# A two-layer vision tower: layer 0's attention loop in another order on all five engines

## The chip, the cores and the metric

One core of one Trainium2 chip runs the whole tower in one launch. The metric is the device time of that launch in microseconds (us). A core has TensorE (PE in the rows; PEld is its weight load), VectorE (DVE), ScalarE (ACT), GpSimd (POOL) and SyncE (SP, which here only issues DMAs), each with its own in-order program, and 16 DMA engines. The programs meet only through semaphores: an instruction adds to one when it is done, and `wait_ge` holds an engine's whole program until a semaphore has a value.

## What is computed

32 images are cut into 36 patches and projected to 256 features; with a class token that makes 37 tokens an image. Two layers follow, each an attention and a block with a mixture of experts. The change is in the two attentions of layer 0, called **rel** (scores with relative distances) and **causal** (masked), and in the router of its mixture. Cut to that:

```python
def rel(h):                       # layer 0, first attention; h is layer-normed
    q, k, v = heads(h @ Wq + bq), heads(h @ Wk + bk), heads(h @ Wv + bv)
    s = q @ k.T + einsum('bhld,lrd->bhlr', q, pos) + einsum('bhrd,lrd->bhlr', k, pos)
    ctx = softmax(s / sqrt(D)) @ v
    return layernorm(ctx @ Wo + bo + h) * gamma + beta
def causal(x):                    # first half of the following block
    h = layernorm(x); q, k, v = ...
    a = softmax(where(causal, q @ k.T / sqrt(D), -inf)) @ v @ Wo + bo + x
    logits = layernorm(a) @ Wr + br          # router: top 2 of 8 experts
h = concat(cls, patches(x) @ W + b)
h = h + rel(layernorm(h))
h = h + causal_and_mixture(layernorm(h))
```

## The kernel before

**Tiling.** Three images (111 tokens, `TOK`) are one group, and there are 11 groups (`GROUPS`). A group's tokens lie on 111 partitions. All is f32. The program has these stages, one after the other: layer 0's attentions, a loop over groups (0 to about 434 us of the trace); the last group's causal attention, the router's choice and the scatter of the chosen rows to DRAM (to 489); the first mixture (to about 725); layer 1's two attentions, again a loop over groups (to about 985); the second mixture and the output.

**The loop of layer 0.** `first_layer(n)` exists once for each engine and writes out that engine's order by hand. A turn n works on the rel attention of group n and on the causal attention of group m = n - 1, and already embeds group n + 1. Turns 0, 1 and 10 are written out, turns 2 to 9 are a hardware loop (`Fori`). What follows the loop does the causal attention of group 10 alone, with the router's choice beside it, and is also written out on each engine.

TensorE's turn (L697) is: the distance products (`distances`, L636, four parts, the instructions of L654), the transposition of the causal input (`transpose_in`, L549), values of rel (`project_values`, L569), queries and keys of causal (`project`, L558), its values, the scores of both (`scores`, L580), `embed` of n + 1 (L632), three halves of `hold_clock` (L542), the transposed probabilities of causal (L591), one half of `hold_clock`, its contexts (L602), one half, its transposed contexts (L613, L615), the same for rel, the output products (L622), the router's transposition (L664) and product (L671), and `project` of rel n + 1. `hold_clock` multiplies a weight matrix into a bank that nobody reads: two halves are one product of 512 columns. Another 14 halves stand in turn 0, 6 in turn 10 and 8 + 1 + 18 + 1 + 1 + 4 in what follows the loop.

VectorE's turn (L1630) is: the statistics and norm of causal's input m (`causal_pre`, waits for H of group m, which the last turn's `rel_post` wrote), `keys` (L1348) and `values` (L1358) of rel, the same for causal, `shift` (mask or distances added, row maximum, subtraction: L1371 or L1368, L1378, L1381) and `normalise` (L1388 to L1390) of causal, the same for rel with `rel_embed` of n + 1 in between, `causal_post` and `causal_norm`, and `rel_post`. ScalarE empties PSUM banks (L1003 to L1109) and does the exponentials (L1058). GpSimd does the inverse roots (L1975, L2003), the biases (L1985, L1986, L2008) and the sum of the two distance scores (`rel_sum`, L1990).

**The distance scores' way.** TensorE makes products of q and k with 73 distance vectors; ScalarE copies them to `qe` (L1092, in `sb_mid`); SP writes them to `scratch_q` and `scratch_k` in DRAM (L441) and reads them back skewed, in six pieces each (L458), to `relb` (also `sb_mid`); GpSimd adds the two, and VectorE's `shift` of rel reads the sum.

**Banks.** PSUM has eight banks. Rel has banks 0 to 3, causal 4 to 7, by role (`attention`, L190): 0 values and transposed probabilities, 1 and 2 queries, keys, scores and contexts, 3 the rest. The distances use banks 0 to 3 in pairs (`rel_banks`), each pair twice. There is one buffer of each kind (probabilities `pr`, `pT`, values `vB`, keys `kB`, ...) for each of the two attentions; `x3`, the input spread for the values, lies in `pT`.

**Links.** Where an engine reads what it has just written, it adds to a semaphore of its own and waits for it (`link`). ScalarE's queue also writes zeros over the mixture's DRAM rows, 1.3 MB a turn (`empty_slots`). In front of the loop SP loads constants; after turn 0 it loads the rest of them and the first two experts' weights, 6 MB and more.

## Time and profile before

| | us |
|---|---|
| three runs | 1132.55, 1135.63 (median), 1136.64 |
| the profiled execution | 1135.87 |
| its span, first to last instruction | 1134.0 |
| granted clock, mean of the span | 0.892 of 2.4 GHz |

| engine | busy us | share |
|---|---|---|
| TensorE | 957.5 | 84% |
| VectorE | 490.2 | 43% |
| ScalarE | 360.7 | 32% |
| GpSimd | 247.0 | 22% |

A granted clock of 1.00 is 2.4 GHz and 0.50 is 1.2 GHz; the profile shows no third level, and a number in between is a mean over a stretch. Busy time of PE includes the products that nobody reads, and a product at the lower clock is busy for longer, so a busy PE is not yet a PE that does useful work at its peak. The chain of waits that the page gives is, in layer 0, mostly "issue", so the turn has to be read from timelines.

### The profile page before, as it was taken

The page shows a single profiled execution, that of the slowest core. Times are in us where ns is not written, and L with a number is a line of the kernel's source. Part 1 is how long each engine was busy: PE and PEld are TensorE (multiplying, and loading weights), DVE is VectorE, ACT ScalarE, POOL GpSimd, SP SyncE. Part 2 cuts the span into 40 slices and gives each one's busy share as a digit, 9 for nine tenths or more (in the row PEclk, how much of TensorE's full clock was granted, in tenths as well). Part 3 has the DMA queues.
Part 4 walks back from the last instruction along what each step waited for, and adds up shares of the span by engine and source line. Part 5 has one row for each costly group of instructions (what it writes and reads, how often), then busy time and mean ns, then how long its engine had stood idle before and what let it go on. Part 6 is the DMA issues. An engine that isn't in the chain of part 4 may idle for free.

```text
span 1134.0 us, 17964 instructions
## 1 busy us (share of the span) xinstructions
PE 957.5 (84%) x6188; PEld 736.9 (65%) x6189; DVE 490.2 (43%) x1205; ACT 360.7 (32%) x841; POOL 247.0 (22%) x374
## 2 busy tenths in 40 slices
PE   6889898988898989778898979699999997889930
PEld 4567676766676766457786865478878875467720
DVE  3264556455645555400111011368686765211235
ACT  1144433343334332112222242145554642011100
POOL 1022212221222111700000000233332311700065
PEclk8899899889988888989999999699999997899975
DMA  5932323322332223213313243000000000225431
GB/s 201 297 71 57 105 68 91 79 97 75 91 79 99 61 57 112 81 39 108 108 37 112 111 176 139 25 17 9 14 10 8 5 1 1 75 93 175 150 95 51
DMA packets 74670, 92.91 MB, mean 82 GB/s; under 512 B 53160, under 2 KB 58712, under 8 KB 71844
## 3 DMA queue, kind: packets, MB, share of 16 engines
q1 hardware_dynamic: 68948, 65.87, 19.5%
q0 software_dynamic: 5376, 12.87, 3.7%
q10 hardware_dynamic: 304, 13.63, 3.2%
q8 instruction: 24, 0.39, 0.2%
q14 instruction: 18, 0.15, 0.0%
HBM read 68.76 MB, written 38.39 MB: 94 GB/s over the span
## 4 chain that ended last, share of the span: by engine, by line
PE 42%; issue 28%; DVE 11%; POOL 8%; DMA 5%; ACT 2%; SPq 1%; DVEq 1%; POOLq 1%; ACTq 0%
PE banks L797 6%; PE banks L785 6%; PE banks L837 3%; PE banks L845 3%; PE banks L558 3%; PE banks L883 3%; PE banks L602 2%; PE banks L580 2%; PE banks L622 2%; DMA sb_x_rows<-XS_dram 2%; PE banks L542 2%; PE banks L908 2%; PE banks L891 1%; PE banks L569 1%; POOL sb_mid L1990 1%
## 5 line engine op out<-in xcount | busy, mean ns | idle before, releaser
L797 PE MATMUL banks<-sb_x_T,sb_w_up 128*128 128x256 f32 (+1 forms) x448 | 101.8, 363 | 16.5 <-issue 14.5
L542 PE MATMUL banks<-sb_mats 128*128 128x512 f32 (+1 forms) x258 | 111.9, 566 | 0.0
L797 PEld LDWEIGHTS banks<-sb_x_T,sb_w_up 128*128 128x128 f32 x448 | 81.9, 203 | 31.0 <-issue 20.3
L1193 ACT ACTIVATE sb_mid<-banks,sb_b_up 128x256 f32<-128x256 f32 x112 | 52.8, 474 | 145.7 <-PE banks L797 145.7
L785 PE MATMUL banks<-sb_w_dn,sb_mid 128*128 128x256 f32 x368 | 97.1, 384 | 0.0
L1758 DVE TENSOR_SCALAR sb_x_T<-banks,sb_cols 128x256 f32<-128x256 f32 x30 | 14.9, 538 | 164.5 <-issue 153.5
L542 PEld LDWEIGHTS banks<-sb_mats 128*128 128x128 f32 x258 | 50.0, 203 | 43.7 <-issue 41.6
L785 PEld LDWEIGHTS banks<-sb_w_dn,sb_mid 128*128 128x128 f32 x368 | 67.4, 193 | 7.5
L569 PE MATMUL banks<-sb_mats,sb_causal_pT 128*111 128x256 f32 x264 | 63.3, 391 | 0.0
L2048 POOL DMA_DIRECT2D XS_dram<-sb_y_rows x14 | 10.1, 720 | 204.1 <-DVE sb_y_rows L1772 204.1
L1058 ACT ACTIVATE sb_causal_pr<-sb_causal_sc 111x592 f32<-111x592 f32 x22 | 27.3, 1243 | 81.0 <-DVE sb_causal_sc L1381 72.4
L569 PEld LDWEIGHTS banks<-sb_mats,sb_causal_pT 128*111 128x111 f32 x264 | 45.8, 180 | 11.1 <-issue 1.7
L2024 POOL DMA_INDIRECT XS_dram<-sb_SRC,sb_slot x44 | 42.3, 962 | 41.1 <-issue 25.2
L558 PE MATMUL banks<-sb_causal_xT,sb_mats 128*128 128x111 f32 x352 | 45.5, 284 | 0.9 <-ACT sb_causal_xT L1003 0.4
L837 PE MATMUL banks<-sb_x_T,sb_w_up 128*128 128x384 f32 x128 | 44.4, 501 | 1.2 <-DVE sb_x_T L1785 1.2
L558 PEld LDWEIGHTS banks<-sb_causal_xT,sb_mats 128*128 128x128 f32 x352 | 43.4, 198 | 2.6 <-ACT sb_causal_xT L1018 0.8
L845 PE MATMUL banks<-sb_w_dn,sb_mid 128*128 128x256 f32 x192 | 43.9, 379 | 0.0
L1203 ACT ACTIVATE sb_mid<-banks 128x384 f32<-128x384 f32 x32 | 15.7, 491 | 86.5 <-PE banks L837 86.5
L580 PE MATMUL banks<-sb_causal_kB,sb_causal_qM 64*111 64x148 f32 x528 | 39.1, 294 | 2.3 <-DVE sb_causal_kB L1348 1.3
L602 PE MATMUL banks<-sb_causal_vB,sb_causal_pT 111*37 111x48 f32 (+1 forms) x792 | 35.7, 213 | 5.7 <-ACT sb_causal_pT L1068 5.7
L1785 DVE COPY sb_x_T<-banks 128x768 f32<-128x768 f32 x8 | 7.7, 958 | 75.5 <-PE banks L825 75.5
L845 PEld LDWEIGHTS banks<-sb_w_dn,sb_mid 128*128 128x128 f32 x192 | 35.9, 190 | 6.3
(299 smaller groups left out, 1862.1 us busy)
## 6 DMA issues: line engine op xcount, KB each, us to landing
sb_w_up<-in_e_w SPq DMA_DIRECT2D x8, 1024.0 KB, 5.3
sb_w_dn<-in_e_w SPq DMA_DIRECT2D x8, 1024.0 KB, 7.6
scratch_q<-sb_mid SPq DMA_DIRECT2D x11, 511.0 KB, 3.3
scratch_k<-sb_mid SPq DMA_DIRECT2D x11, 511.0 KB, 4.1
sb_w_up<-in_g_w SPq DMA_DIRECT2D x8, 512.0 KB, 4.7
sb_w_dn<-in_g_w SPq DMA_DIRECT2D x8, 512.0 KB, 5.6
sb_x_rows<-XS_dram SPq DMA_DIRECT2D x15, 256.0 KB, 2.7
sb_x_rows<-in_xT SPq DMA_DIRECT2D x11, 333.0 KB, 3.0
```

Of the source, the lines that this page charges most:

```text
L542: nc.tensor.matmul(free[:, 0:wide_], dense[:, 0:128], dense[:, 0:wide_], start=True, stop=True)
L558: last = nc.tensor.matmul(dst[:, m * TOK:(m + 1) * TOK], mat(f"{p}_W{w}", c, m * 128, (m + 1) * 128), L["xT"][:, c, :], start=(c == 0), st ...
L569: last = nc.tensor.matmul(dst, L["x3"][:, c, j, :], mat(f"{p}_Wv", c), start=(c == 0), stop=(c == CT - 1))
L580: last = nc.tensor.matmul(dst[:, :, c * HQ:(c + 1) * HQ], L["qM"][rows_, c, j, :], L["kB"][rows_, c, j * SEQ:(j + 1) * SEQ, :], start=(j = ...
L602: last = nc.tensor.matmul(L["c_psum"][j // 2][top:top + SEQ, at:at + h * HD], L["pT"][0:h * SEQ, t, j * SEQ:(j + 1) * SEQ], L["vB"][0:h * ...
L785: return nc.tensor.matmul(bank[5 + t][:, 0:E], mid[:, f, t * TILE:(t + 1) * TILE], w_dn[b][:, f * E:(f + 1) * E], start=(f == 0), stop=(f ...
L797: last = nc.tensor.matmul(bank[f % RING][:, 0:n * TILE], w_up[b][:, at:at + 128], x_T[:, c, 0:n * TILE], start=(c == 0), stop=(c == CT - 1))
L837: last = nc.tensor.matmul(bank[f % RING][:, 0:CHUNK], w_up[b][:, at:at + 128], x_T[:, c, :], start=(c == 0), stop=(c == CT - 1))
L845: last = nc.tensor.matmul(bank[6 + t // 2][:, t % 2 * E:(t % 2 + 1) * E], mid[:, f, t * TILE:(t + 1) * TILE], w_dn[b][:, f * E:(f + 1) * E ...
L883: last = nc.tensor.matmul(dst, ln["xT"][:, c, :], mat(f"l_W{w}", c), start=(c == 0), stop=(c == CT - 1))
L1193: nc.scalar.activation(mids[0][:, f, :], bank[f % RING][:, 0:STEP], ACT.Gelu, bias=b_up[b][:, f:f + 1])\
L2024: pool.indirect_dma_start(out=M["XS"], out_offset=bass.IndirectOffsetOnAxis(ap=slot[:, at:at + 1], axis=0), in_=SRC_pad[:, g * E:(g + 1) * ...
```

## The change

`first_layer` is written anew on all engines, and a turn n now holds work of five groups: the rel attention of n up to its scores (r0), the rest of rel of n - 1 from its shift to its output (r1), the input statistics and norm of causal n - 2 (f2, VectorE and GpSimd alone), causal n - 3 from the transposed input to its contexts (f3), and of causal n - 4 the transposed contexts, the output and the router (f4). Turns 0 to 3 and 11 and 12 lack some of the five; turns 4 to 10 are the loop. After turn 12 group 9's last part and the whole causal attention of group 10 follow.

- All `hold_clock` calls in the turns are gone; behind them 8 + 1 + 1 + 4 halves stay before the last `rank` and 22 after it, and 8 ahead of turn 0.
- `embed(0)` stood ahead of the wait for the constants and now stands behind it, in turn 0.
- PSUM banks are given by what is alive together (`BANKS`): queries and keys share one bank (their 2 x 222 columns), scores have two, contexts of both kinds one, and so on. The four parts of the distances go to the bank pairs 4, 6, 0, 4 (`DISTANCE_BANKS`), and k comes before q.
- Where a bank or a buffer is taken over, the new owner waits (`after`): TensorE 12 times in a turn, for instance for ScalarE's copies of the distances ahead of `contexts` (part 1), `rows_T0` (part 2) and `transpose_ctx` (part 3).
- ScalarE copies keys before queries, and its `copy_three` of group n waits for the contexts of n - 1, as `x3` lies in `pT`.
- SP sends k first and then q; the read of q waits for rel's shift of n - 1.
- `causal_pre` becomes `causal_stat` and `causal_in`, `normalise` becomes `sums` and `scaled`, and `rel_post` leaves its second half to `rel_out`, with other work between the halves. VectorE has 17 linked waits in a full turn, as before; their count is kept for both attentions together.
- Router logits of layer 0 go to column 480 of bank 0 (or 1); ranks move to columns 256 and up.

```diff
-        DVE_LINKS = {"rel": 10, "causal": 7}
+        BANKS = dict(
+            rel=in_banks(bank[1][:, 0:W2], bank[1][:, W2:2 * W2], bank[3], bank[6], 1, (bank[2], bank[4]),
+                         (bank[7][:, 0:E], bank[7][:, E:2 * E]), bank[5], bank[5], bank[3][:, 0:W2]),
+            causal=in_banks(bank[5][:, 0:W2], bank[5][:, W2:2 * W2], bank[0], bank[7], 5, (bank[4], bank[7]),
+                            (bank[0][:, 0:E], bank[0][:, E:2 * E]), bank[0], bank[2], bank[6][:, 0:W2]),
...
+        DISTANCE_BANKS = (4, 6, 0, 4)
...
             def first_layer(...):                              # TensorE; the old order is in the text
+                if f3:
+                    after(pe, a1["s_vB"], n)
+                    transpose_in(a2, n - 3)
+                if f4:
+                    transpose_ctx(a2, n - 4)
+                if f3:
+                    after(pe, a1["s_stat2"], n - 1)
+                    project(a2, n - 3, "f")
+                if r0:
+                    embed(n)
+                if f3:
+                    after(pe, a2["s_cT"], n - 3)
+                    project_values(a2, n - 3, "f")
+                    scores(a2, n - 3)
+                if r0:
+                    transpose_in(a1, n)
+                if r1:
+                    transpose_probs(a1, n - 1)
+                if r0:
+                    project(a1, n, "a")
+                if f4:
+                    after(pe, a1["s_pT"], n)
+                    output(a2, n - 4, "f")
+                if r0:
+                    distances(n)
+                if r1:
+                    after(pe, s_qe, 4 * n + 2, 4 * GROUPS)
+                    after(pe, a2["s_vB"], n - 2)
+                    contexts(a1, n - 1)
+                if f4:
+                    after(pe, s_qe, 4 * n + 3, 4 * GROUPS)
+                    rows_T0(n - 4, router0_psum[0])
+                if r0:
+                    project_values(a1, n, "a")
+                if r1:
+                    after(pe, s_qe, 4 * n + 4, 4 * GROUPS)
+                    transpose_ctx(a1, n - 1)
+                if f3:
+                    transpose_probs(a2, n - 3)
+                if f4:
+                    logits0(n - 4, router0_psum[0])
+                if r1:
+                    output(a1, n - 1, "a")
+                if f3:
+                    after(pe, s_lg, n - 3)
+                    after(pe, a2["s_vB"], n - 2)
+                    contexts(a2, n - 3)
+                if r0:
+                    scores(a1, n)
...
             def first_layer(...):                              # ScalarE: without the ifs
+                    empty_slots(zeros)
+                    copy_scaled(a2, n - 3, "f")
+                    ctx_T(a2, n - 4, "f_bv")
+                    queries_keys(a2, n - 3, "f_bq", "f_bk")
+                    exps(a1, n - 1)
+                    copy_in(a1, n)
+                    probs_T(a1, n - 1)
+                    queries_keys(a1, n, "a_bq", "a_bk")
+                    distances(n, (0, 1, 2))
+                    exps(a2, n - 3)
+                    spread_queries(a1, n)
+                    after(act, a1["s_c_psum"], n)
+                    copy_three(a1, n)
+                    distances(n, (3,))
+                    ctx_out(a1, n - 1)
+                    normed_T(n - 4, router0_psum[0])
+                    ctx_T(a1, n - 1, "a_bv")
+                    probs_T(a2, n - 3)
+                    ctx_out(a2, n - 3)
...
             def first_layer(...):                              # VectorE: without the ifs
+                    dve.wait_ge(s_relsum, n)
+                    shift(a1, n - 1, distance_scores)
+                    keys(a2, n - 3)
+                    rel_embed(n)
+                    sums(a1, n - 1)
+                    rel_norm(n)
+                    scaled(a1, n - 1)
+                    causal_stat(n - 2)
+                    values(a2, n - 3)
+                    shift(a2, n - 3, causal_mask)
+                    keys(a1, n)
+                    causal_post(n - 4)
+                    causal_norm(n - 4)
+                    sums(a2, n - 3)
+                    scaled(a2, n - 3)
+                    values(a1, n)
+                    logits0(n - 4, router0_psum[0])
+                    rel_post(n - 1)
+                    causal_in(n - 2)
+                    rel_out(n - 1)
...
             def first_layer(...):                              # GpSimd: without the ifs
+                    rel_sum(n - 1)
+                    rel_biases(n - 1)
+                    rel_rstd(n)
+                    causal_rstd(n - 2)
+                    causal_rstd2(n - 4)
+                    causal_bias(n - 3)
+                    rel_rstd2(n - 1)
```

## Rows read from the trace of the kernel before

**Rows 1.** Stretches of layer 0: us, busy time of each engine (instructions), granted clock, DMA share, GB/s

```profile
24.00:58.14 34.14, 27.73 (x165) 19.89 (x165) 10.00 (x22) 8.27 (x21) 2.91 (x5) 0.78 0.77 253
...
134.00:172.00 38.00, 33.18 (x278) 25.84 (x274) 20.93 (x45) 15.19 (x39) 7.82 (x13) 0.91 0.31 85
...
433.90:489.00 55.10, 43.37 (x201) 23.95 (x200) 24.98 (x106) 8.93 (x22) 25.23 (x31) 0.90 0.30 90
```

**Rows 2.** Timeline of PE in one turn: start, us, engine, line, tiles, count, [idle before]

```profile
187.65 2.84 PE L632 MATMUL banks<-sb_wtok,sb_x_rows 128*111 128x256 f32 x12
...
211.07 1.25 PE L654 MATMUL banks<-sb_relq,sb_rel_qT 64*111 64x148 f32 x16 [0.39 <-ACT sb_rel_qT L1038]
...
215.13 2.81 PE L569 MATMUL banks<-sb_mats,sb_rel_pT 128*111 128x256 f32 x12
217.78 1.93 PE L558 MATMUL banks<-sb_causal_xT,sb_mats 128*128 128x111 f32 x16
219.55 2.76 PE L569 MATMUL banks<-sb_mats,sb_causal_pT 128*111 128x256 f32 x12
222.23 1.77 PE L580 MATMUL banks<-sb_causal_kB,sb_causal_qM 64*111 64x148 f32 x24
...
225.44 2.84 PE L632 MATMUL banks<-sb_wtok,sb_x_rows 128*111 128x256 f32 x12
228.12 1.45 PE L542 MATMUL banks<-sb_mats 128*128 128x512 f32 x4
230.10 0.83 PE L591 MATMUL banks<-sb_ident,sb_causal_pr 111*111 111x111 f32 x6 [0.53 <-DVE sb_causal_pr L1390]
...
231.85 1.52 PE L602 MATMUL banks<-sb_causal_vB,sb_causal_pT 111*37 111x48 f32 x36 [0.47 <-ACT sb_causal_pT L1068]
```

**Rows 3.** Short stretches of the same turn, columns as in rows 1

```profile
191.00:193.00 2.00, 1.47 (x10) 0.88 (x8) 1.90 (x5) 0.00 (x0) 0.00 (x0) 1.00 0.62 159
...
197.00:199.00 2.00, 1.59 (x11) 1.24 (x12) 1.42 (x4) 0.60 (x2) 0.00 (x0) 1.00 0.00 0
...
201.00:203.00 2.00, 2.00 (x24) 1.58 (x20) 1.10 (x5) 0.31 (x2) 0.83 (x2) 0.50 0.00 0
```

**Rows 4.** The same view of a turn of layer 1

```profile
773.00:793.00 20.00, 19.52 (x166) 16.22 (x165) 15.32 (x39) 10.55 (x25) 6.72 (x11) 1.00 0.05 13
```

**Rows 5.** Timeline of DVE in one turn

```profile
213.23 0.80 DVE L1315 TENSOR_SCALAR sb_causal_xin<-sb_H,sb_causal_mv,sb_causal_rs 111x256 f32 x1 [1.24 <-POOL sb_causal_rs L2003]
...
224.05 0.78 DVE L1371 TENSOR_TENSOR sb_causal_sc<-banks,sb_causal 111x592 f32<-111x592 f32 x1 [0.69 <-PE banks L580]
...
228.18 0.77 DVE L1388 TENSOR_REDUCE sb_causal_sm<-sb_causal_pr 111x16 f32<-111x592 f32 x1 [1.30 <-ACT sb_causal_pr L1058]
```

**Rows 6.** Timelines of ACT, the SP queue and POOL: the distance scores' way through DRAM

```profile
213.40 1.20 ACT L1092 ACTIVATE sb_mid<-banks 111x592 f32<-111x592 f32 x2 [0.32 <-PE banks L654]
...
214.63 0.32 SPq L441 DMA_DIRECT2D scratch_k<-sb_mid  x1
...
223.55 1.45 POOL L1990 TENSOR_TENSOR sb_mid<-sb_mid 111x592 f32<-111x592 f32 x1 [7.14 <-DMA sb_mid<-scratch_k]
```

**Rows 7.** Timelines of PE, DVE and POOL at the start

```profile
5.96 5.46 PE L632 MATMUL banks<-sb_wtok,sb_x_rows 128*111 128x256 f32 x12 [5.96 <-DMA sb_wtok<-in_wtok]
...
19.56 3.76 PE L558 MATMUL banks<-sb_rel_xT,sb_mats 128*128 128x111 f32 x16 [1.81 <-ACT sb_rel_xT L1003]
...
14.28 0.27 DVE L1627 MEMSET sb_y_back<- 112x256 f32 x1 [4.83 <-DMA sb_rows<-in_rows]
...
38.05 1.43 POOL L1990 TENSOR_TENSOR sb_mid<-sb_mid 111x592 f32<-111x592 f32 x1 [19.34 <-DMA sb_mid<-scratch_k]
```

**Rows 8.** Timelines of DVE, POOL and PE at the end of layer 0's attention

```profile
439.62 0.77 DVE L1488 MAX8 sb_top<-sb_lg 111x8 f32<-111x8 f32 x10
...
453.40 1.18 POOL L2024 DMA_INDIRECT XS_dram<-sb_SRC,sb_slot  x1 [12.89 <-issue]
...
488.98 1.12 PE L778 MATMUL banks<-sb_ident,sb_x_rows 128*128 128x128 f32 x4 [5.49 <-DMA sb_x_rows<-XS_dram]
```

More of the change, by code:

```diff
@@ L354, in carry_pe, with after @@
             nc.tensor.matmul(free[0:1, 0:1], ident[:, 0:1], ident[:, 0:1], start=True, stop=True)
-        def rel_banks(u):
-            return 2 * (u % 2)
+        def after(eng, done, count, most=GROUPS):
+            if not isinstance(count, int):
+                eng.wait_ge(done, count)
+            elif count > 0:
+                eng.wait_ge(done, min(count, most))
         def tied(eng):
@@ L634, in embed, with distances @@
                 last.then_inc(s_tok, 1)
-            def distances(n, causal):
-                for i, (x, table) in enumerate(((a1["qT"], relq), (a1["kT"], relk))):
+            def distances(n):
+                for i, (x, table) in enumerate(((a1["kT"], relk), (a1["qT"], relq))):
                     for part in range(2):
@@ L769, in _ @@
-            router(logits0_psum, m, s_nT, nT, wr0, s_log)
+            hold_clock(bank[3], 4)
+            rows_T0(m, router0_psum[1])
+            logits0(m, router0_psum[1])
             def walked():
@@ L864, in _ @@
             rank(m0, last=True)
-            hold_clock(bank[2], 22)
+            hold_clock(bank[3], 22)
             pe.wait_ge(m0["s_plan"], 1)
@@ L1734, in _ @@
             m = GROUPS - 1
-            causal_pre(m)
+            causal_post(m - 1)
+            causal_norm(m - 1)
+            keys(a2, m)
+            logits0(m - 1, router0_psum[1])
             choose0()
             gates0()
-            keys(a2, m)
             values(a2, m)
             places(m0)
-            shift(a2, m, "causal")
-            normalise(a2, m)
+            shift(a2, m, causal_mask)
+            sums(a2, m)
+            scaled(a2, m)
             causal_post(m)
             causal_norm(m)
-            logits0(m)
+            logits0(m, router0_psum[1])
             choose0(last=True)
```

490 lines of the change are left out of this document (215 added, 275 removed).

## The prediction

> **What bounds the kernel now.** I read first the table of stretches. Layer 0's attentions take the first 434 us of a span of 1134.0, eleven turns of about 38 us, and what follows up to the first mixture takes another 55 [rows 1]. In a turn PE is busy for 33 of 38 us, DVE for 21, ACT for 15 and POOL for 8 [rows 1]. So no engine is full, and PE's share has to be looked into. That is what the timeline of PE is for [rows 2]. One turn is 225.44 - 187.65 = 37.8 us, from `embed` to `embed`. The work in it, at the full clock: values 2.65 for each attention (215.13 to 217.78), project 1.77 each (217.78 to 219.55), the scores of both 3.2 (222.23 to 225.44), embed 2.7 (225.44 to 228.12), distances 2.5 (two halves of 1.25, the second an estimate by the first), contexts 1.5 each, transposed probabilities 0.8 each; I estimate the small steps that have no row, the transposed contexts, outputs, inputs and the router, at 5.1 together by the size of their products. The sum is 5.3 + 3.5 + 3.2 + 2.7 + 2.5 + 3.0 + 1.7 + 5.1 = 27.0, and as each row's end overlaps the next start by about 0.1, **26.4 us** is real work. The other 11.4 us are products that nobody reads (1.45 us at 228.12 and two shorter ones, 2.3), idle time of PE ahead of steps whose input is not there yet (0.53 ahead of the row at 230.10 is one of eight or so in a turn; 38.0 - 33.2 = 4.8 in rows 1), and a lower clock: in a turn the granted clock falls from 1.00 to 0.50 after a stretch in which PE was busy for only 1.47 to 1.59 of every 2 us [rows 3]. A mean of 0.91 over a turn [rows 1] is (1 - 0.91) x 2 x 38 = 6.8 us at 1.2 GHz, worth 3.4 us. 2.3 + 4.8 + 3.4 = 10.5, which leaves 0.9 for small things.
>
> The idle times have one cause: within a turn the causal chain (scores, shift, exponentials, sums, probabilities, contexts, output) runs nearly end to end, with DVE and PE taking turns; DVE waits 1.30 us for the exponentials [rows 5], PE then waits for DVE.
>
> **The turn after the change.** I walked one full turn, each engine in its new order, each step starting when its engine is free and its semaphores are there, with durations from the rows and, for small steps without one, from the same turn of the timelines (0.2 to 1.2 us each); t = 0 is the end of `scores` of rel n - 1 on PE. PE: transposed input and contexts of causal 0 to 1.25, project to 3.0, embed to 5.7, causal values to 8.35, its scores to 9.95, rel's transposed input to 10.2 and probabilities to 10.9, rel project to 12.65, output of n - 4 to 13.55. DVE in this time: rel shift from about 1.2 (below) to 4.1 (three passes of which the first and the last take 0.78 [rows 5] and the reduction 1.2), keys to 5.3, `rel_embed` from 5.85 (embed's end) to 7.0, sums to 8.1, norm 8.5, scaled 9.3, `causal_stat` 9.95, causal values 10.9, causal shift to 13.7. So two engines arrive at `distances` nearly together: part 0 needs the bank that the shift has read, and begins at 13.75. The parts end at 16.15, contexts of rel at 17.6. `rows_T0` needs DVE's keys and `causal_norm`, 13.7 + 1.15 + 2.55 = 17.4, and ends at 17.85. Then comes the one wait of note: rel's values need `copy_three`, which stands on ACT behind three copies of distances, the causal exponentials and the contexts: 17.75 + 0.15 + 0.75 = 18.65, so **PE idles 0.85**. Values to 21.35, transposed contexts 22.35 (ACT's copy of part 3 is done at 19.25), causal probabilities 23.0 (DVE had them at 19.45), router 23.4, output 24.3, contexts 25.75, scores **27.35**. DVE's tail is rel_post 25.6, causal_in 26.4 to 27.2 (0.80 us each where POOL works beside it [rows 5], half that elsewhere), rel_out 27.8 to 28.65, inside the next turn's first microsecond. So the turn is PE's 26.4 of work and 1.0 of idle. The removed products cost nothing to leave out as long as the clock stays up; what is late next is `copy_three` (0.85) and DVE's chain from `rel_embed` to `causal_norm`, which has 0.2 us of slack at 13.7 and 17.4.
>
> The **distance scores** are the one chain that DMA carries. Now it takes from the last copy's end, 213.40 + 1.20 = 214.6, to the end of the sum at 223.55 + 1.45 = 225.0: 10.4 us [rows 6]. After the change k is sent first and only q is sent and read behind the last copy (3.3 us to land, about 2.1 to issue six reads, 1.9 to land, 1.45 to sum, estimated from the same stretch; the bounds are 8.8 and the 10.4 of today). I take 9.3: 19.25 + 9.3 = 28.55, t = 1.2 of the next turn. DVE waits there with keys and `rel_embed` queued behind, but these aren't due before 5.85, so it is hidden; the cover is 1.7 us, and beyond that a late sum costs one for one.
>
> Will the clock stay up without the filling products? Row evidence for it is layer 1 in this same trace: its loop has the same style of order, PE busy for 19.52 of 20 us with one filling product, and a granted clock of 1.00 [rows 4]. In my walk PE is busy for 26.4 of 27.4. The page "TensorE: Matmul & The Clock Gate" of the Trainium skill (section "Why this matters for your kernels") asks for a TensorE kept continuously busy and so speaks against taking filling products out of a sparse turn; rows 3 agree for today's turn and rows 4 for a dense one. If its rule held against the change here, the time would be the first rival's.
>
> I take 0.8 us a turn for waits that the walk rounds away and a few falls of the clock: **28.2 us**. Seven full turns are 197 us.
>
> **Start, fill and drain.** Today PE embeds group 0 at 5.96, the constants are there at 14.28, and rel's project runs at 19.56, at the low clock (3.76 us for what takes 1.77) [rows 7]. `embed(0)` moves behind the constants: a loss, bounded by 2.7 (full clock) and 5.46 (its row, low clock); with the statistics behind it I take 3.8. Turn 0 then ends at 37, and its last copy of distances at 33. Until the loop is full, not PE but rel's own chain sets the pace: 9.3 (DMA and sum) + 2.9 (shift) + 1.1 (embed's norm input) + 1.1 + 0.4 + 0.8 (transposed and copied) + 1.8 (project) + 0.6 (copies) + 2.4 (distances) + 3.0 (contexts, `copy_three`, last copy) = 23.4 at the full clock; PE is mostly idle and so low in clock, 3.6 more: 27. The last copies are at 33, 61 (one more for the weights that SP's queue loads at that time), 88 and 115, and turn 3 ends on PE at **123**. The rows of today for the wait are DVE's at 39.5 behind the sum at 38.05 [rows 7].
>
> Turns 4 to 10 end at 123 + 197 = 320. Turn 11 takes 20 (rel 10 without anything new to embed), turn 12 about 18, bounded by DVE (shift, norm and sums of causal 9 and 8 in a row, 7.5 us, with the exponentials between). Then group 9's output and norm (6.5), its logits behind the last group's values (3.5), and the choice begins at 48.5. From there on the end of today holds: the choice begins at 439.62, the scatter at 453.40 and the mixture's first transpositions at 488.98 [rows 8]. The scatter to the mixture, 35.6 us of GpSimd's issues, is untouched. The choice to the scatter took 13.8; it takes 9.4, since `values` of the last group is ready. Sum 48.5 + 9.4 + 35.6 + 1.1 (the last group's inverse root arrives late between the scatters) = 94.6; 6.4 for a sparse PE at the low clock makes **101**. The mixture starts at 320 + 101 = 421 instead of 489.0. Everything behind it is the same.
>
> **Sum.** 421 - 489 = -68 us: about -67 from seven turns 9.6 shorter, the rest from fill and drain that cancel each other. Against the profiled execution, whose span is 1134.0 and time 1135.87 (0.24 us above the median of 1135.63), that is 1135.9 - 68 = **1068 us**. Its own range: a turn of 27.4 to 30.5 (-6 to +16), start and fill 6 either way, drain -5 to +6: 1054 to 1092.
>
> **Rivals.** *The clock falls in each turn as today.* For it: the stretch 13.5 to 18.7 has PE busy for 4.1 of 5.2 us, and 21.35 to 25.75 is small transpositions and contexts. Against: rows 4. Price 3.4 us a turn [rows 1], 24 us: **1092**. *VectorE becomes the bound.* It has 21 us of busy time, 23 with its gaps, in 27.4, and the slack at two places is 0.2 us. If each of some ten waits in its order costs 0.3 us more, the turn is 30.8: 1068 + 18 = **1086**. *The distance scores are late.* For it: ACT's zeros, 1.3 MB, are issued near the end of the reads. The page "DMA: Bandwidth & Descriptors" of the Trainium skill ("Issuing engines are not separate DMA queues") has all queues on the same 16 engines; no row here shows the two at once. A sum 5 us late costs 5 - 1.7 = 3.3 a turn: **1091**. *The stages don't overlap as meant*, as there is one buffer of each kind: if `copy_three` and the shared banks hold PE for 5 us more in a turn (the idle time of today, 4.8, stays), the turn is 33: **1102**. *Slower than before:* the clock stays low for most of the turn, since nothing fills the gaps. At 1.2 GHz project takes 3.76 instead of 1.77 [rows 7, 2], so the 26.4 us of work become some 50, and the kernel 1068 + 7 x 22 = **1222**. It decides from 9.7 us more a turn (68 / 7), that is 19 us of a turn at the low clock, against 6.8 now.
>
> **How the numbers follow.** Forecast 0.60; clock 0.12; VectorE 0.11; late distance scores 0.06; no overlap 0.08; slower 0.03. The likeliest is 1068. For 8 in 10 the range takes in the forecast's own, the clock, VectorE and the late sum: 1054 to 1094. All but the last case are faster by over 0.5%, which is about what a measurement of this kernel can tell from no change (1130 to 1141.5). Faster 0.95, same 0.02, slower 0.03.
>
> **What would show it.** Right: `embed` to `embed` at 28 us in turns 4 to 10; PE busy for 95% of them at a clock of 0.95 or more; the longest idle time of PE in a turn under a microsecond, ahead of rel's values, released by ACT's `copy_three`; DVE's idle time ahead of the rel shift small and released by POOL's sum; the first transposition of the mixture near 421. Wrong: a turn over 31 us, and then the clock (about 0.9, no long waits), DVE (PE waits for shift or `causal_norm`), or the sum (DVE waits over 3 us at the start of the turn) tells which rival it was. Turns 1 and 2 should take 27 us although they hold half the work; if they take 20, the fill was priced too high.

## The result, and the profile after

The changed kernel takes **1069.04 us** (median of four executions, 1066.28 to 1070.7) against 1135.1 us for the kernel before on the same chip: a ratio of 0.9414, 95% interval 0.9387 to 0.9442. The forecast was 1068. Its profiled execution has a span of 1066.0 us, 68.0 less than before, and a mean granted clock of 0.898.

The table of stretches of the changed kernel, three of the fill, then one full turn; the columns are those of [rows 1]:

```profile
20.00:66.25 46.25, 31.20 (x236) 25.99 (x237) 11.20 (x23) 14.05 (x31) 3.86 (x7) 0.78 0.71 218
66.25:96.50 30.25, 20.84 (x170) 17.10 (x169) 12.69 (x31) 9.73 (x23) 5.87 (x11) 0.89 0.37 104
96.50:130.30 33.80, 27.89 (x254) 23.23 (x254) 18.70 (x39) 13.70 (x35) 8.71 (x14) 0.90 0.34 85
239.90:267.30 27.40, 26.95 (x265) 22.03 (x264) 21.09 (x45) 14.58 (x38) 7.12 (x13) 1.00 0.45 118
```

A full turn takes 27.4 us, and PE is busy for 26.95 of them at a granted clock of 1.00, without a product that nobody reads. Before, it was busy for 33.18 of 38 at 0.91 [rows 1]. The groups of `hold_clock` products by line, before (L542) and after (L549), 258 and 142 of them:

```profile
L542 PE MATMUL banks<-sb_mats 128*128 128x512 f32 (+1 forms) x258 | 111.9, 566 | 0.0
```
```profile
L549 PE MATMUL banks<-sb_mats 128*128 128x512 f32 (+1 forms) x142 | 68.9, 631 | 0.0
```

One turn on PE's timeline, some of its rows, which answer to [rows 2]:

```profile
239.88 2.75 PE L638 MATMUL banks<-sb_wtok,sb_x_rows 128*111 128x256 f32 x12
255.16 2.84 PE L576 MATMUL banks<-sb_mats,sb_rel_pT 128*111 128x256 f32 x12 [0.41 <-ACT sb_rel_pT L1039]
262.36 1.77 PE L587 MATMUL banks<-sb_rel_kB,sb_rel_qM 64*111 64x148 f32 x24
267.27 2.76 PE L638 MATMUL banks<-sb_wtok,sb_x_rows 128*111 128x256 f32 x12
```

From `embed` to `embed` it is 267.27 - 239.88 = 27.39 us, and all seven turns agree in this to 0.01. They end at 318.84 and begin at 127.11, 191.7 us in all. In the whole turn only one row has idle time ahead of it: 0.41 us, for `copy_three`. The waits of [rows 2] are gone from the turn.

Fill and drain are another matter. The fill is low in clock (0.78, 0.89, 0.90 above). In the drain, PE's timeline has these waits and slow products, up to the mixture's first transposition:

```profile
318.84 0.41 PE L556 MATMUL banks<-sb_ident,sb_causal_xin 111*128 111x111 f32 x2
333.56 0.60 PE L672 MATMUL banks<-sb_ident,sb_causal_work 111*128 111x111 f32 x2 [2.80 <-DVE sb_causal_work L1355]
343.80 3.75 PE L565 MATMUL banks<-sb_causal_xT,sb_mats 128*128 128x111 f32 x16
347.35 4.10 PE L576 MATMUL banks<-sb_mats,sb_causal_pT 128*111 128x256 f32 x12
359.00 0.60 PE L672 MATMUL banks<-sb_ident,sb_causal_work 111*128 111x111 f32 x2 [4.80 <-DVE sb_causal_work L1355]
...
391.50 1.46 PE L598 MATMUL banks<-sb_ident,sb_causal_pr 111*111 111x111 f32 x6 [6.80 <-DVE sb_causal_pr L1422]
424.72 0.75 PE L809 MATMUL banks<-sb_ident,sb_x_rows 128*128 128x128 f32 x4 [3.17 <-DMA sb_x_rows<-XS_dram]
```

Project takes 3.75 us at 343.80 and took 2.01 in the turn. From the end of turn 10 (318.84) to the mixture (424.72) it is 105.9 us.

### The profile page after: what moved, and what is told of

The parts are those of the page before. It is cut to its first block, busy times and chain, and to the rows that moved or that the text cites. A ratio compares the mean times of both kernels' runs of the same rounds, so it can differ in the third digit from the quotient of the medians.

```text
span 1066.0 us, 17822 instructions
## 1 busy us (share of the span) xinstructions
PE 898.1 (84%) x6072; PEld 704.7 (66%) x6073; DVE 488.5 (46%) x1205; ACT 357.8 (34%) x841; POOL 239.9 (23%) x374
## 4 chain that ended last, share of the span: by engine, by line
PE 62%; DVE 12%; issue 9%; DMA 6%; ACT 5%; POOL 3%; SPq 2%; DVEq 1%; POOLq 0%; ACTq 0%
PE banks L565 7%; PE banks L828 6%; PE banks L816 6%; PE banks L576 5%; PE banks L587 4%; PE banks L868 4%; PE banks L609 4%; PE banks L876 3%; PE banks L629 3%; PE banks L914 3%; PE banks L638 2%; PE banks L598 2%; PE banks L939 2%; PE banks L620 2%; PE banks L549 1%
## 5 line engine op out<-in xcount | busy, mean ns | idle before, releaser
L549 PE MATMUL banks<-sb_mats 128*128 128x512 f32 (+1 forms) x142 | 68.9, 631 | 0.0
L565 PE MATMUL banks<-sb_causal_xT,sb_mats 128*128 128x111 f32 x352 | 49.6, 300 | 1.5 <-ACT sb_causal_xT L1049 1.0
L549 PEld LDWEIGHTS banks<-sb_mats 128*128 128x128 f32 x142 | 30.2, 217 | 30.5 <-issue 29.3
L565 PEld LDWEIGHTS banks<-sb_causal_xT,sb_mats 128*128 128x128 f32 x352 | 46.0, 211 | 3.3 <-issue 1.1
L587 PEld LDWEIGHTS banks<-sb_causal_kB,sb_causal_qM 64*111 64x111 f32 x528 | 35.2, 178 | 11.1 <-issue 7.6
```

Source lines behind the costliest of these rows:

```text
L549: nc.tensor.matmul(free[:, 0:wide_], dense[:, 0:128], dense[:, 0:wide_], start=True, stop=True)
L565: last = nc.tensor.matmul(dst[:, m * TOK:(m + 1) * TOK], mat(f"{p}_W{w}", c, m * 128, (m + 1) * 128), L["xT"][:, c, :], start=(c == 0), st ...
L587: last = nc.tensor.matmul(dst[:, :, c * HQ:(c + 1) * HQ], L["qM"][rows_, c, j, :], L["kB"][rows_, c, j * SEQ:(j + 1) * SEQ, :], start=(j = ...
```

## The experiments

All ratios are to the kernel before, executed beside it. Besides the times I compare two points of each profiled execution: PE's `embed` in turn 4 (130.32 us in the changed kernel), where the fill is over, and the mixture's first transposition (424.72). The first mixture itself takes 215 to 225 us in these 14 profiled executions though its code is the same in all, so effects of a few us are read from the two points and not from the total.

### The unread products: removed from the old order, put back into the new

```diff
  # in the turn of the kernel before
- hold_clock(bank[3], 6 if last else 3)
+ if last:
+     hold_clock(bank[3], 6)
  transpose_probs(a2, m)
- hold_clock(bank[3], 1)
  contexts(a2, m)
- hold_clock(bank[3], 1)
```

> The kernel before without the five halves of unread products in each of its nine looped or written turns with a causal part. Theory (in that sparse turn they lie beside waits and lift the clock): PE idles where they stood and the granted clock of a turn falls from 0.91 to 0.85 or less, so nothing is won: 1128 to 1150 us. Rival (they cost what they take, 2.3 us a turn): 9 x 2.3 = 21 us less, 1115 us, with the clock as it was.

Measured: 1135.64 us, ratio 1.0007 (0.9983 to 1.0031). Nothing is won by leaving them out. A stretch of the old loop without them, in the table of stretches:

```profile
134.00:172.00 38.00, 31.55 (x265) 25.40 (x264) 21.00 (x46) 14.90 (x38) 7.81 (x13) 0.86 0.31 85
```

PE is busy for 1.6 us less than in the same stretch of [rows 1], and the clock is 0.86 instead of 0.91 (over three such stretches, 134 to 248, 0.84 instead of 0.88). So the 2.3 us of products became idle time and a lower clock. A turn is no shorter for it: six turns (151.47 to 380.45) take 38.2 us each, where the kernel before takes 37.7 (149.77 to 375.73), and the mixture starts at 493.39 instead of 488.98. Of the three terms into which I split the old turn, this one was no gain by itself; the new order is what removes all three.

```diff
  # embed(n), full turns only, behind the wait for vB
+ hold_clock(bank[3], 3)
  # full turns, ahead of causal's output
+ hold_clock(bank[2], 2)
```

> The changed kernel with the five halves put back in its seven full turns: three ahead of embed, two ahead of the output of causal. Theory (PE alone sets the turn, and its clock is already full): each turn grows by their whole time, 27.4 to 29.7 us, 7 x 2.3 = 16 us in all: 1085 us. Rival (VectorE or the distance scores set the turn, PE has room): under 5 us more, 1069 to 1074 us.

Measured: 1080.6 us, ratio 0.9526 (0.9486 to 0.9566). PE's wait ahead of rel's values in two turns shows the period:

```profile
235.06 2.84 PE L576 MATMUL banks<-sb_mats,sb_rel_pT 128*111 128x256 f32 x12 [0.49 <-ACT sb_rel_pT L1043]
264.62 2.84 PE L576 MATMUL banks<-sb_mats,sb_rel_pT 128*111 128x256 f32 x12 [0.48 <-ACT sb_rel_pT L1043]
```

264.62 - 235.06 = 29.56, 2.17 more than 27.39 and close to the products' 2.3. PE sets the turn, and nothing gives way beside it. Seven turns are 15.2 us; the mixture starts 12.6 later (437.33). The missing 2.6 are outside the full turns: turn 4 begins 1.4 us earlier (125.67 instead of 127.11), and from the end of turn 10 (332.66) to the mixture it is 104.7 us instead of 105.9. These are differences of the size that the fill and the drain show between kernels anyway; no run here settles their cause.

### How much room VectorE has

```diff
  # VectorE's turn, full turns; e3: ahead of values(a2), e4: ahead of values(a1)
+ nc.vector.memset(y_rows[:], 0.0)
+ nc.vector.memset(x_T[:], 0.0)
```

> The changed kernel with two memsets of 768 columns, estimated at 0.8 us each by the passes over 592 columns, in VectorE's turn ahead of the values of causal, in the part between the embedding and the causal norm where my walk left 0.2 us. They compute nothing. Theory: 1.6 - 0.2 = 1.4 us more a turn, in seven turns 10 us: 1079 us, and PE idles ahead of the distances (released by the causal shift) and the router's transposition. Rival (there is over 1.6 us of room there too): 1069 us, a turn of 27.4 us.

> The same two memsets in the same turns, but ahead of the values of rel, where VectorE waits 1.83 us for PE. Theory (VectorE's order has room here, PE sets the turn): no more than 1 us in all, 1069 to 1071 us. Rival (VectorE is the bound as a whole, by its sum of busy times): as much as with the memsets in the other place, 1079 us.

Measured: in the tight place 1074.21 us (0.9483, 0.9444 to 0.9522), in the other 1066.82 us (0.9419, 0.9378 to 0.946). The pair takes 1.4 us. VectorE's rows of the first, and PE's row that follows from them:

```profile
250.95 0.70 DVE L1681 MEMSET sb_y_rows<- 128x768 f32 x1
251.76 0.70 DVE L1682 MEMSET sb_x_T<- 128x768 f32 x1
252.37 0.96 DVE L1397 TENSOR_TENSOR sb_causal_vB<-banks,sb_third_of_head 111x512 f32<-111x512 f32 x2
```
```profile
256.22 1.25 PE L662 MATMUL banks<-sb_relk,sb_rel_kT 64*111 64x148 f32 x16 [1.20 <-DVE sb_causal_sc L1408]
284.87 1.25 PE L662 MATMUL banks<-sb_relk,sb_rel_kT 64*111 64x148 f32 x16 [1.20 <-DVE sb_causal_sc L1408]
```

284.87 - 256.22 = 28.65, a turn 1.26 longer, so 0.15 of the 1.4 us was room; my walk had 0.2. Seven turns are 8.8 us, but the mixture starts only 4.1 later (428.85): from the end of turn 10 (327.03) it is 101.8 us instead of 105.9, and there project of turn 12 met the full clock, in 2.04 us instead of 3.75. So the total is 5 us under my 1079 by what happens in the drain, not in the turns. PE waits 1.20 us for the causal shift, as the first theory has it. In the other place the turn stays at 27.39 (240.72 to 268.11), and the rival of a bound by VectorE's sum of work is out.

### Where the fill's time is

```diff
+ embed(0)                       # in place of the wait for the patches alone
  hold_clock(bank[6], 8, wtok...)
  pe.wait_ge(s_const, 16 * N_CONST)
- first_layer(0, ...)
+ first_layer(0, ..., embedded=True)      # leaves embed(0) out
```

> The changed kernel with embed(0) back ahead of PE's wait for the constants, as before the change; the rest as changed. Theory (the way of rel's group 0 sets the whole fill): the first transposed input moves from 19.98 to about 17.4, each later step of the fill by the same 2.6 us, and so the end: 1066.5 us. Rival (behind turn 0 the fill waits for loads by DMA that start at a fixed time): the turns from 1 on start where they did, 1069 us.

Measured: 1067.16 us, ratio 0.9393 (0.9357 to 0.9429), the same as the changed kernel by its interval. The first transposed input is at 17.57 as expected (19.98 in the changed kernel), but of these 2.4 us only 0.95 are left in turn 1 (45.43 against 46.38), and turn 4's `embed` is at 130.66, no earlier than 130.32. The fill doesn't hand on what turn 0 gains. The rival's reason had to be looked for.

```diff
  # turns 0, 1, 2, ahead of transpose_in(a1, n), behind waits until bank 5 is free
+ hold_clock(bank[5], (5, 18, 12)[n])
  # turn 3, ahead of scores(a2, 0), behind a wait until bank 4 is free
+ hold_clock(bank[4], 8)
```

> The changed kernel with unread products in PE's waits of the fill: 5, 18 and 12 halves ahead of the transposed input of turns 0, 1 and 2, and 8 halves ahead of causal's scores in turn 3. Theory (the fill is rel's chain with PE's steps at 1.2 GHz in it): 1.8 + 4.3 + 2.6 + 2.0, in all 9 to 11 us less: 1059 us. Rival (the loads of constants and experts' weights on the DMA engines set turns 1 and 2): under 3 us less, 1066 to 1069 us.

Measured: 1069.41 us, ratio 0.9423 (0.9396 to 0.9451): nothing, and my theory falls. The clock did rise: from 34 to 66 us the granted clock is 1.00 instead of 0.73, from 96 to 129 it is 1.00 instead of 0.90. Yet turn 4's `embed` is only 1.1 us earlier (129.17). SP's timeline (start and time of each issue) in turn 1, of the changed kernel and then of this one:

```profile
55.64 0.33 SPq L453 DMA_DIRECT2D scratch_k<-sb_mid  x1
60.55 3.67 SPq L472 DMA_DIRECT2D sb_mid<-scratch_k  x6
```
```profile
51.03 0.33 SPq L453 DMA_DIRECT2D scratch_k<-sb_mid  x1
60.19 2.94 SPq L472 DMA_DIRECT2D sb_mid<-scratch_k  x6
```

k is written 4.6 us earlier (and q 5.5 earlier), yet the reading of k starts at the same time, as it waits for the write to land: that takes 9.1 us here, 4.9 in the changed kernel and 3.3 in a full turn. The DMA engines are full up to there with the experts' weights (issued at 42 to 46 us in the changed kernel; DMA share 0.95 to 1.03 in each 5 us from 40 to 55). In turn 3 there is a second wait of this kind. ScalarE's issue of zeros, SP's reads and GpSimd's sum, from the timelines of the changed kernel:

```profile
89.66 1.43 ACTq L1161 DMA_DIRECT2D XS_dram<-in_c_spare  x1
```
```profile
88.14 3.37 SPq L472 DMA_DIRECT2D sb_mid<-scratch_k  x6
91.62 7.95 SPq L472 DMA_DIRECT2D sb_mid<-scratch_q  x6
```
```profile
101.03 1.43 POOL L2040 TENSOR_TENSOR sb_mid<-sb_mid 111x592 f32<-111x592 f32 x1 [7.45 <-DMA sb_mid<-scratch_q]
```

The reads of q take 7.95 us to issue where every full turn has 2.1 to 2.2, since the zeros of 89.66 fell in between. The sum is some 6 us late. That is the rival "late distance scores", and it did happen, once.

```diff
  # SP: the two load_expert(...) calls go from behind turn 0 to behind the last relative_block
  # ScalarE: the zeros of turn 3
- if zeros is not None:
+ if zeros is not None and f4:
      empty_slots(zeros)
  ...
      probs_T(a1, n - 1)
+ if zeros is not None and not f4:
+     empty_slots(zeros)
```

> The changed kernel with two blocks of transfers taken out of the way of the distance scores in the fill: the first two experts' weights (6 MB, issued at 42 to 46 us) are loaded behind the last turn's reads, and the first zeros (issued at 89.66, amid turn 2's skewed reads, whose q part then takes 7.95 us to issue instead of 2.1) go behind the transposed probabilities of turn 3. No products are added. Theory (the fill waits for the distance scores' transfers, in turn 1 behind the weights and in turn 3 behind the zeros): turn 3's sum starts at 95.5 instead of 101.03, turn 4's embed at 124 instead of 130.3; turn 1 gains under 1.5 us, as there PE's low clock hides the wait: 1062 us. Rival (the transfers beside it do not matter): 1069 us.

Measured: **1060.64 us**, ratio 0.9361 (0.9339 to 0.9382). Turn 3's sum (POOL) is at 93.37, where it was at 101.03, and turn 4's `embed` at 122.70: 7.6 us earlier, 1.3 more than I expected. The two moves were made in one run, but they can be told apart by place: turn 3's `embed` is 1.4 us earlier (95.11 instead of 96.52), which is what the weights' move gave, to within the 1 us or so by which turn 1 starts apart (34.47 and 35.48), and the other 6.2 us come within turn 3, where the zeros were. SP's timeline has these reads for that sum:

```profile
86.19 3.59 SPq L472 DMA_DIRECT2D sb_mid<-scratch_k  x6
89.89 2.10 SPq L472 DMA_DIRECT2D sb_mid<-scratch_q  x6
```

> The same with, in addition, the products in PE's waits of the fill (5, 18, 12 and 8 halves) that alone moved turn 4's embed by 1.1 us only. Theory (in turn 1 two things run in parallel, PE's low clock and the transfer of weights, each of some 5 us, so that taking one away gives nothing and taking both gives 5): turn 4's embed at 117 to 119, 1056 us. Rival (the clock is not on the fill's path at all): as without the products, 1062 us.

Measured: 1066.43 us, ratio 0.9388 (0.9356 to 0.9421), with four executions from 1061.75 to 1076.15: the products gave nothing, and whether they cost something is not clear, as the interval overlaps that of the run before. Up to turn 3 all goes as expected: `embed` of turn 3 is at 91.64 against 95.11. Then the denser turns meet the zeros again, those of turn 3 (issued at 103.09), turn 4 (117.54) and turn 5 (152.96). In the timelines of the profiled execution, the slowest of the four, ScalarE's issue, SP's reads and GpSimd's sums of turns 4 and 5:

```profile
117.54 0.79 ACTq L1168 DMA_DIRECT2D XS_dram<-in_c_spare  x1
```
```profile
118.09 7.06 SPq L472 DMA_DIRECT2D sb_mid<-scratch_q  x6
```
```profile
126.49 1.43 POOL L2049 TENSOR_TENSOR sb_mid<-sb_mid 111x592 f32<-111x592 f32 x1 [8.53 <-DMA sb_mid<-scratch_q]
160.50 1.43 POOL L2049 TENSOR_TENSOR sb_mid<-sb_mid 111x592 f32<-111x592 f32 x1 [7.18 <-DMA sb_mid<-scratch_q]
```

The sum waits 8.53 and 7.18 us, and turn 4 takes 157.36 - 122.10 = 35.3 us. Turn 4's `embed` is at 122.10, where the rival had it, and the total is beyond both expectations; what a product or a transfer is worth in the fill depends on where it lets the next transfer fall. The faster executions of this kernel have no trace, so that they lack these waits is likely, but not shown.

### Where the drain's time is

```diff
  # turns 11 and 12, ahead of rows_T0
+ hold_clock(bank[3], 5 if r1 else 9)
  # behind rank(m0)
- hold_clock(bank[3], 8)
+ hold_clock(bank[3], 21)
```

> The changed kernel with unread products in three waits of PE in the drain: 5 halves ahead of the router's transposition in turn 11 (2.80 us of waiting), 9 in turn 12 (4.80), 21 instead of 8 behind the ranks (6.80 us of waiting behind the 8). Theory (the 6.4 us that I set down for a sparse PE at the low clock are real and can be had back): clock 1.00 from 334 to 404, project 1.8 instead of 3.75 and values 2.75 instead of 4.10 in turn 12, the last group's statistics at least 6 us earlier, GpSimd's gap of 4.39 us between the scatters gone, mixture from 424.7 to about 415: 1060 us. Rival (the drain is a chain of VectorE and ScalarE, and the clock is not on it): 1067 to 1069 us.

Measured: **1061.4 us**, ratio 0.9348 (0.9324 to 0.9372), as the theory has it, though not in each of its steps. PE's timeline has the end of turn 10, project of turn 12 and the mixture:

```profile
317.88 0.41 PE L556 MATMUL banks<-sb_ident,sb_causal_xin 111*128 111x111 f32 x2
339.66 3.57 PE L565 MATMUL banks<-sb_causal_xT,sb_mats 128*128 128x111 f32 x16
417.18 1.11 PE L811 MATMUL banks<-sb_ident,sb_x_rows 128*128 128x128 f32 x4 [4.67 <-DMA sb_x_rows<-XS_dram]
```

From the end of turn 10 to the mixture it is 99.3 us instead of 105.9. In the eight kernels that leave this part as the changed one has it, its own trace included, it is 101.8 to 105.9, so the products gave between 2.5 and 6.6 us; I had set down 6.4 for the low clock. From 329 to 405 us the granted clock is 0.82 instead of 0.66, not 1.00, and project of turn 12 still takes 3.57 us, where I expected 1.8. Here filling products pay, since they stand where PE waits for VectorE's last norm and probabilities and not for itself. The gap between the scatters shrank only from 4.39 to 3.42 us.

```diff
  # GpSimd
- place_rows(m0, range(0, 5)); causal_rstd2(m); place_rows(m0, range(5, EARLY))
+ place_rows(m0, range(0, 7)); causal_rstd2(m); place_rows(m0, range(7, EARLY))
```

> The changed kernel with GpSimd's inverse root of the last group behind 14 of the 20 first scatters instead of behind 10. It computes the same. Theory (the 4.39 us gap at 402.87 lies on the path to the mixture): the 20 scatters run without a gap, the mixture starts 3.5 to 4.2 us earlier, 1065 us. Rival (the last pair of scatters waits for the last group's slots, which hang on that root): 1068 to 1069 us, with the gap moved to the last pair.

Measured: 1065.19 us, ratio 0.9394 (0.9377 to 0.9412); from the executions alone that isn't to be told from the changed kernel. GpSimd's root in the changed kernel and then here:

```profile
402.87 0.27 POOL L2061 TENSOR_TENSOR sb_causal_va<-sb_causal_mv,sb_eps 111x1 f32<-111x1 f32 x1 [4.39 <-DVE sb_causal_mv L1628]
```
```profile
402.23 0.20 POOL L2061 TENSOR_TENSOR sb_causal_va<-sb_causal_mv,sb_eps 111x1 f32<-111x1 f32 x1
411.57 0.94 POOL L2073 DMA_INDIRECT XS_dram<-sb_SRC,sb_slot  x1 [0.95 <-issue]
```

The 4.39 us ahead of the root are gone, and 0.95 us of waiting comes back ahead of the last pair of scatters, where the rival wanted all of it. From the first scatter to the mixture it is 420.40 - 384.75 = 35.7 us instead of 424.72 - 386.01 = 38.7. That stretch is 38.6 to 38.8 in all eight kernels that leave the drain unchanged, so these 3.1 us are the root's.

### All together

> All that is expected to help, together: the transfers moved, the products in the waits of fill and drain, embed(0) ahead of the constants, GpSimd's root behind 14 scatters, and a buffer of its own for rel's x3, so that copy_three need not wait for the contexts. Theory: 1056 - 7.6 (drain) - 1 to 2 (embed(0)) - 1 to 3 (root, of which the drain's products have taken a part) - 7 x 0.41 (PE's last wait in a full turn, so 27.0 us a turn) = 1041 to 1044 us. Rival for the buffer (PE's next wait takes its place): a turn stays at 27.4 us, and the whole is 1044 to 1047 us.

```diff
+ a1["x3"] = y_rows[...]           # its own buffer, no longer part of pT
- after(act, a1["s_c_psum"], n)
  copy_three(a1, n)
```

Measured: a median of 1050.44 us, from 1041.68 to 1058.88; the ratio without the slowest, which is the one that was profiled, is 0.9235 (0.9174 to 0.9297). The buffer gave nothing, as its rival said: a turn is 27.39 us (182.81 to 210.20), and in the timelines `copy_three` (L1050) starts right behind two other ScalarE instructions, and PE still waits 0.41 us for it.

```profile
251.81 0.41 ACT L1095 ACTIVATE sb_rel_qM<-sb_rel_qT 128x222 f32<-128x222 f32 x1
252.09 0.73 ACT L1050 ACTIVATE sb_y_rows<-banks 128x666 f32<-128x666 f32 x1
```
```profile
252.88 2.84 PE L578 MATMUL banks<-sb_mats,sb_y_rows 128*111 128x256 f32 x12 [0.41 <-ACT sb_y_rows L1050]
```

So ScalarE's order holds `copy_three`, not the contexts. Zeros and reads collided here as in the run before (turn 4's sum at 125.41, behind 8.26 us of waiting). The last kernel therefore issues no zeros in turn 3, and leaves the buffer out:

```diff
  # ScalarE
- first_layer(3, f4=False, zeros=0)
+ first_layer(3, f4=False)
- first_layer(GROUPS, r0=False)
+ first_layer(GROUPS, r0=False, zeros=0)
  # GpSimd: range(0, 6), root, range(6, EARLY); the rest as in the run before
```

> The changed kernel with: the experts' weights behind the last turn's reads; the first zeros not in turn 3 but at the start of turn 11; the products in PE's waits of fill and drain; embed(0) ahead of the constants; GpSimd's root behind 12 scatters. Theory (with the products alone, zeros issued at 103.09 and 117.54 fell into the distance scores' transfers of turns 3 and 4, whose sums then waited 8.53 and 7.18 us; without zeros in turn 3 this is gone, and the fill's gain stays): turn 4's embed at 115 to 118, turn 4 of 27.4 to 28 us, no sum waits over 3 us in turns 3 to 10, mixture from about 401 to 404, in all 1042 us and the executions within 4 us of each other. Rival (the timing of zeros against reads is lost whenever the turns before them are dense): a turn 4 or 5 of 33 to 41 us again, 1047 to 1060 us, spread over 10 us.

Measured: **1044.63 us**, ratio 0.9244 (0.9202 to 0.9286), 1043.01 to 1055.29. From its timelines, GpSimd's sums for turns 4 and 5, and PE's `embed` in both:

```profile
113.67 1.44 POOL L2049 TENSOR_TENSOR sb_mid<-sb_mid 111x592 f32<-111x592 f32 x1 [1.58 <-DMA sb_mid<-scratch_q]
140.96 1.43 POOL L2049 TENSOR_TENSOR sb_mid<-sb_mid 111x592 f32<-111x592 f32 x1 [1.38 <-DMA sb_mid<-scratch_q]
```
```profile
116.23 2.76 PE L638 MATMUL banks<-sb_wtok,sb_x_rows 128*111 128x256 f32 x12
143.63 2.76 PE L638 MATMUL banks<-sb_wtok,sb_x_rows 128*111 128x256 f32 x12
```

Neither sum waits over 1.6 us, turn 4 takes 27.40, and the mixture starts at 399.61, 25 us earlier than in the changed kernel. The total is 24 us lower. It is 2.6 us above the expectation, and its executions are spread over 12 us where I expected 4. A wide spread is what the rival had; the trace is of a fast execution, so whether zeros and reads still collide in the slower ones stays open.

## Why the prediction was right, and where it was not

The time came out 1 us from the forecast. The mechanism is the one forecast, but that it hit to 1 us is luck: three terms of the sum missed by 4 to 5 us each, a fourth difference came from code that the change does not touch, and the four cancel. By the prediction's own steps:

- **The walk of one turn** gave 27.35 us; it is 27.39, but of other parts. It had 26.4 us of work and 1.0 of idle time; measured are 27.0 and 0.4. The work was added up to 27.0 first, and then 0.6 was taken off for overlaps, although values, project, scores and `embed` had been taken from start to start and held no overlap: that step was wrong. No step of the walk is off by more than about 0.3 us, and the errors go both ways. VectorE's room ahead of the distances is 0.15 us, shown by the memsets; in the walk PE waits 0.2 there for VectorE, and the text calls this 0.2 slack.
- **"I take 0.8 us a turn for waits that the walk rounds away and a few falls of the clock"** was wrong: there are neither. Seven turns are 191.7 us, not 197: 5.3 us too much.
- **The clock stays up** without the products: 1.00, with PE busy for 26.95 of 27.4 us, as in [rows 4]. That the density holds it up is what these two loops agree on; what is tested is that the products don't. The kernel before without them is no faster, the changed one with them is slower by their length. The rule of the page "TensorE: Matmul & The Clock Gate" of the Trainium skill (section "Why this matters for your kernels"), to keep TensorE continuously busy, is borne out by both, and by the drain, where products in the waits lifted the granted clock from 0.66 to 0.82.
- **PE idles 0.85 us ahead of rel's values, for `copy_three`**: the wait is there, the only one, but 0.41 long, and its cause is not the contexts (17.6 in the walk) but ScalarE's own order. Taking the contexts' wait away changed nothing.
- **The distance scores** take 9.8 us from the last copy's end, 255.65, to the sum's end, 265.44 (9.3 forecast, 8.8 to 10.4 its bounds). VectorE comes to the shift at 265.65 and later waits 0.59 us for `embed`, so the sum could be 0.8 us later for nothing; I had 1.7. The rows of SP's and GpSimd's timelines, which answer to [rows 6]:

```profile
256.09 4.05 SPq L472 DMA_DIRECT2D sb_mid<-scratch_k  x6
260.25 2.20 SPq L472 DMA_DIRECT2D sb_mid<-scratch_q  x6
```
```profile
264.01 1.43 POOL L2040 TENSOR_TENSOR sb_mid<-sb_mid 111x592 f32<-111x592 f32 x1 [0.85 <-DMA sb_mid<-scratch_q]
```

- **Start and fill**: turn 3 ends at 127.1, not 123. Up to turn 2 the fill was ahead of the forecast (q written at 30.52, 59.54 and 86.33; last copies forecast at 33, 61 and 88). The step that failed is the one for turn 3: I had let its sum come as in every turn, and it came 6 us late, behind ScalarE's zeros; its q was written at 118.90, where I had the last copy at 115. The run with the zeros moved has turn 4's `embed` at 122.70. The rival "late distance scores" had a chance of 0.06 for the full turns, where the zeros are issued 0.5 us behind the last read (235.47 against 234.99); I did not price it for the one turn where they aren't. `embed(0)` behind the constants cost 2.4 us in turn 0 (I had 3.8), and nothing by turn 4. The 3.6 us for PE's low clock in each turn of the fill are not a term that can be added to the rest: with the clock up alone, turn 4's `embed` came only 1.1 us earlier, and with the transfers moved as well the products took 3.5 us off up to turn 3's `embed` (91.64 instead of 95.11).
- **The drain** is 105.9 us, not 101. The choice begins at 377.29, 58.4 us after turn 10, where I had 48.5 (its parts add up to 48.0) and 6.4 for the low clock; the two came out 3.5 too short. The step that failed is turn 12: it takes 26.0 us (341.65 to 367.67) and not 18, and turn 11 takes 22.8 and not 20; that is 10.8 more, and the 6.4 set apart for the low clock cover only part of it. Choice to scatter is 8.7 (9.4 forecast), and the scatters to the mixture 38.7 instead of 35.6 + 1.1: the late root that I had priced at 1.1 costs 3.1, by the run with the root moved.
- **"Everything behind it is the same"**: the mixture starts at 424.72, 64.3 us earlier than before, and not 68. The other 3.7 us came from behind, above all the first mixture: 713.74 - 488.98 = 224.8 us before and 643.58 - 424.72 = 218.9 after, by the same code. That is within the 215 to 225 of all runs, so it can't be told from the spread of the same code.
- **The price of the VectorE rival** has a slip: ten waits of 0.3 us on a turn of 28.2 make 31.2, not 30.8, and 1089 instead of 1086. Nothing hangs on it.

So -5.3 (turns), +4.1 (fill), +4.9 (drain) and -3.7 (behind) make the hit. The range of 1054 to 1094 was right to be wider than the hit suggests.

## What to carry to other kernels

When a loop gets dense on one engine, walk one steady turn with durations of the trace, start to start, and take no margin on top without a reason; here the walk was right to 0.04 us in sum, with 0.6 us of work missing and 0.6 us of waits too many inside. The larger uncertainty is in fill and drain, where each written-out turn has other waits and needs its own walk. Filling products are worth their place only where the engine waits for another one and the clock matters afterwards; take them out of a dense turn. In the fill they raised the clock and won nothing, as a transfer lay beside them. Give bulk transfers a place by what they would delay: a write of 1.3 MB that is harmless half a microsecond behind the small reads costs six to eight when a faster turn moves the reads under it.

## What the runs showed of the hardware

**An addition on VectorE waits for one on GpSimd.** The last step of rel, in the kernel before 0.425 us each (mean of 8, L1404), takes 1.31 (mean of 7) and up to 1.51 after, because it now meets the sum of the distance scores. VectorE's rows around it:

```profile
263.65 0.42 DVE L1437 TENSOR_TENSOR sb_rel_work<-sb_rel_work,sb_rows 111x256 f32<-111x256 f32 x1
264.21 1.51 DVE L1438 TENSOR_TENSOR sb_H<-sb_rel_work,sb_rel_hold 111x256 f32 x1
265.65 0.76 DVE L1406 TENSOR_TENSOR sb_rel_sc<-banks,sb_mid 111x592 f32<-111x592 f32 x1
```

It starts at 264.21, while the sum runs from 264.01 to 265.44, and ends at 265.72. An equal addition just ahead of it, with no GpSimd work beside it, takes 0.42. The page "SBUF — State Buffer" of the Trainium skill (section "Who interferes with whom") says that a VectorE instruction with two SBUF inputs and a GpSimd instruction that reads SBUF exclude each other and the later one waits for the whole of the earlier; these rows agree, and so does the order of the two in other turns: in turn 4 the addition starts 0.22 us ahead of the sum (154.72 against 154.94) and takes 0.43; at 236.32 the sum starts 0.06 behind VectorE's other addition, and it is the sum that takes longer, 1.65 us instead of 1.43. My 0.80 us for `causal_in` beside GpSimd's work [rows 5] sat on the wrong instruction: it is 0.40 after. Here it costs nothing, as the shift behind it needs the sum anyway.

**Traffic of another queue shows as issue time.** SP issues the six reads of q in 2.1 us as a rule, and in 7.95 and 7.06 us where ScalarE's 1.3 MB of zeros were issued among them or half a microsecond ahead. By the page "DMA: Bandwidth & Descriptors" of the Trainium skill (section "Issuing engines are not separate DMA queues"), DMAs run on the same 16 engines and interleave there, whichever engine started them. The rows agree.

**The same code meets two clocks.** With nothing changed in the drain, project in turn 12 took 3.75 us in the changed kernel and 2.04 in the one with `embed(0)` early. The full turns between are the same, and turn 12 begins at 341.65 in the one and at 341.77 in the other. From the end of turn 10 to the mixture it is 105.9 us in the first and 102.0 in the second. What decides between the two clocks no run here shows.
